# Norms of one half placed beside other work, and the maxima of batch 1 interleaved with the weights of batch 0, in a four-layer stack

**Profile.** How to read it: one execution, slowest core, us unless ns; L and a number is a source line. 1 busy time by engine, 2 the same in 40 slices (tenths; PEclk the granted TensorE clock), 3 DMA queues, 4 the chain that set the end, 5 groups by cost and what they waited for, 6 DMA issues and landing times.

```text
span 1027.3 us, 10953 instructions
## 1 busy us (share of the span) xinstructions
PE 888.3 (86%) x4452; PEld 417.7 (41%) x4452; DVE 518.3 (50%) x702; ACT 463.3 (45%) x691; POOL 46.2 (4%) x39
## 2 busy tenths in 40 slices
PE   3986799989999999876799979988788997877977
PEld 2533344453434445352226237243355444523232
DVE  3377999832422032236534055079369475944242
ACT  3454222444244125242251731666675578513434
POOL 0000000200000000001200000000011001100000
PEclk9899999989899999957897995999889998987999
DMA  9000000000000000200000000000000000000101
GB/s 377 4 1 0 1 0 0 0 1 1 1 0 1 0 1 1 85 37 0 1 1 1 1 0 2 1 1 0 1 1 1 1 0 1 1 0 1 40 2 41
DMA packets 3004, 15.60 MB, mean 15 GB/s; under 512 B 656, under 2 KB 912, under 8 KB 2320
## 3 DMA queue, kind: packets, MB, share of 16 engines
q1 hardware_dynamic: 2816, 12.88, 3.2%
q0 software_dynamic: 144, 2.10, 0.5%
HBM read 12.87 MB, written 2.10 MB: 15 GB/s over the span
## 4 chain that ended last, share of the span: by engine, by line
PE 68%; DVE 17%; ACT 10%; issue 3%; DMA 1%; DVEq 0%; POOLq 0%; SPq 0%; POOL 0%; ACTq 0%
PE ps L390 67%; ACT AR L600 2%; DVE VB L611 2%; DVE AR L1830 1%; DVE AR L1934 1%; DVE AR L1992 1%; DVE AR L1999 1%; DMA CX<-in_ctxT 1%; DVE AR L1995 1%; DVE AR L1987 1%; DVE VB L1695 1%; DVE AR L621 1%; ACT AR L605 1%; DVE AR L488 1%; ACT AR L603 1%
## 5 line engine op out<-in xcount | busy, mean ns | idle before, releaser
L390 PE MATMUL ps<-AR,WA 128*128 128x512 f32 (+3 forms) x808 | 357.9, 605 | 15.1 <-DVE AR L2001 3.6
L390 PEld LDWEIGHTS ps<-AR,WA 128*128 128x128 f32 (+2 forms) x808 | 151.3, 193 | 209.2 <-issue 189.6
L390 PE MATMUL ps<-AR,CN 128*128 128x512 f32 (+3 forms) x336 | 131.6, 649 | 24.0 <-DVE AR L477 12.6
L390 PE MATMUL ps<-AR 128*64 128x128 f32 (+4 forms) x684 | 101.5, 428 | 12.0 <-ACT AR L1578 6.2
L390 PEld LDWEIGHTS ps<-AR,CN 128*128 128x128 f32 (+2 forms) x336 | 45.1, 175 | 85.0 <-issue 41.9
L621 DVE TENSOR_TENSOR AR<-ps,AR 128x512 f32<-128x512 f32 x24 | 16.6, 692 | 118.2 <-ACT AR L605 118.2
L390 PEld LDWEIGHTS ps<-AR 128*64 128x64 f32 (+4 forms) x684 | 53.9, 172 | 54.6 <-issue 18.4
L600 ACT ACTIVATE AR<-ps 77x2048 f32<-77x2048 f32 x24 | 44.0, 1869 | 65.3 <-PE ps L390 65.3
L611 DVE TENSOR_REDUCE VB<-ps 128x16 f32<-128x1232 f32 x32 | 45.4, 1441 | 45.0 <-PE ps L390 45.0
L390 PE MATMUL ps<-KF,AR 32*128 32x77 f32 x1024 | 46.6, 350 | 10.9 <-DVE X L1903 4.9
L1934 DVE SCALAR_TENSOR_TENSOR AR<-AR,VC 128x512 f32<-128x512 f32 x72 | 50.5, 749 | 5.2 <-ACT AR L1526 4.3
(11 more groups left out here) (290 smaller groups left out, 1045.6 us busy)
## 6 DMA issues: line engine op xcount, KB each, us to landing
WA<-in_m SPq DMA_DIRECT2D x1, 2856.0 KB, 9.3
WA<-in_m SPq DMA_DIRECT2D x1, 2560.0 KB, 15.6
X<-in_xT POOLq DMA_DIRECT2D x1, 2048.0 KB, 9.2
WA<-in_m SPq DMA_DIRECT2D x1, 2048.0 KB, 20.6
out<-X SPq DMA_DIRECT2D x4, 512.0 KB, 3.1
WB<-in_m SPq DMA_DIRECT2D x1, 1024.0 KB, 22.4
AR<-in_rows SPq DMA_DIRECT2D x1, 640.0 KB, 9.9
WA<-in_m SPq DMA_DIRECT2D x1, 512.0 KB, 16.4
```

Source lines behind the costliest of these rows:

```text
L390: return nc.tensor.matmul(out, lhsT, rhs, start=first, stop=last)
```

**Old kernel.**

| what | value |
|---|---|
| time, median of 3 runs | 1027.07 us (1023.48 to 1028.34) |
| profiled execution, its own time | 1029.31 us |
| its span | 1027.3 us |
| TensorE (PE) busy | 888.3 us, 86% |
| TensorE weight loads (PEld) busy | 417.7 us, 41% |
| VectorE (DVE) busy | 518.3 us, 50% |
| ScalarE (ACT) busy | 463.3 us, 45% |
| GpSimd (POOL) busy | 46.2 us, 4% |
| mean granted TensorE clock | 0.909 |
| chain that ended last | PE 68%, DVE 17%, ACT 10%, issue 3%, DMA 1% |

**Computes.**

```python
# second layer: queries from x, keys from a context of 77 positions, then self attention over 1024 positions
cross_attended = gelu(attended @ fc1_w.T + fc1_b) @ fc2_w.T + fc2_b
norm_cross = _layernorm(cross_attended, norm3_w, norm3_b)
self_attended = softmax(norm_cross @ norm_cross.T * scale) @ norm_cross
x = norm_F_L + gamma2 * (cross_attended + gamma1 * self_attended)
# third layer: 16 heads over 77 keys, then layer norm
x = layernorm(x + mha(x @ Wq + bq, K, V) @ Wo) * ln_gamma + ln_beta
# last layer: a gated state-space block, then 8 heads over 77 keys
zxbcdt = rms(x, m_norm_w) @ in_proj_w
xBC = silu(conv4(xBC)); y = scan(xh, B, C, dt) + D_skip * xh
h = x + rms(y * silu(z), gnorm_w) @ out_proj_w
out = h + mha(ln(h) @ Wq, ctx @ Wk, ctx @ Wv, mask) @ Wo
```

**Modification.** Three things. In the second layer the maxima of batch 1 are taken one row tile at a time, alternating with the weights of batch 0, and the output projections move between the weights of later units; the third layer's first queries start before the last output projection. In the third layer the squares, roots and scaling of half 0's norm, and the root-mean-square norm that opens the last layer, move into half 1's attention. In the last layer half 0's layer norm goes into the state-space block's second half, and half 1's goes into half 0's attention. Loops over halves are unrolled, and some tiles move to other memory.

```diff
+        TILES = {0: ((0, 2, 0), (2, 3, 2), (3, 5, 0), (5, 6, 2), (6, 8, 0)),
+                 1: ((0, 2, 0), (2, 3, 2), (3, 5, 0), (5, 6, 2), (6, 8, 0)),
+                 2: ((0, 2, 0), (2, 4, 4), (4, 6, 0), (6, 8, 4)),
+                 3: ((0, 2, 0), (2, 4, 4), (4, 6, 0), (6, 8, 4))}
+        DONE = (0, 5, 10, 14, 18)
+        KEEPS = (3, 3, 3, 7)
+        OUTS = (2, 6)
...
+        RT2 = [CV[0][:, b, :] for b in range(B)]
+        SQ2 = XCM[1]
...
+        free = sizes[1]
+        SQL = [WA[:, free + b * DC * T:free + (b + 1) * DC * T].rearrange("p (c t) -> p c t", c=DC) for b in range(B)]
+        RTL = [WA[:, free + (B * DC + b) * T:free + (B * DC + b + 1) * T] for b in range(B)]
+        assert free + (B * DC + B) * T <= sizes[0]
+        XL = [KB[:, b * DC * T:(b + 1) * DC * T].rearrange("p (c t) -> p c t", c=DC) for b in range(B)]
+        QL = [WB[:, b * DC * T:(b + 1) * DC * T].rearrange("p (c t) -> p c t", c=DC) for b in range(B)]
...
+                    if ready and k == 0:
+                        ready(g)
...
+                    if meanwhile and b == 0:
+                        meanwhile(g)
...
+                if then and g == 0:
+                    then()
...
+                        if (j, b, k) in ((1, 0, 0), (1, 0, 3), (1, 1, 1)):
+                            yield "l3", 0, j, (0, 0, 0, 1)[k] if b == 0 else 2
...
+                    if j and b:
+                        yield "l3", 0, j, 3
...
+                if j:
+                    yield "l3", 0, j, 4
...
-                pool.wait_ge(*after(of("x4", b), J))
+                pool.wait_ge(*after(of("y7", b), SUB * J))
...
+            def maxima1(t):
+
+                if t >= 2:
+                    pe.wait_ge(*after("mn", t + 3))
+                for half in range(2):
+                    g = 2 * (t % 2) + half
+                    last = mm(ps[:, 4 + g, :], USR[rows(g), 1, t * P:(t + 1) * P], YSR[rows(g), 1, half * T:(half + 1) * T])
                 last.then_inc(sem("p1"), 1)
...
+            linear(0, 0)
+            pe.wait_ge(*after("ys", B * J))
+            maxima(0, 4)
+            pe.wait_ge(*after("xev", 1))
+            maxima(1, 0)
+            pe.wait_ge(*after("mn", 1))
+            maxima(2, 4)
+            pe.wait_ge(*after("mn", 2))
+            maxima(3, 0)
+            pe.wait_ge(*after("mn", 3))
+            linear(1, 4)
+            pe.wait_ge(*after("mn", 4))
+            turned(0, 0)
+            pe.wait_ge(*after("xev", 2))
+            maxima1(0)
+            maxima1(1)
+            pe.wait_ge(*after("um", 1))
+            weights(0, 0, 0)
+            weights(0, 1, 0)
+            maxima1(2)
+            weights(0, 2, 1)
+            maxima1(3)
+            weights(0, 3, 2)
+            maxima1(4)
+            values(0, 0)
+            weights(0, 4, 3)
+            maxima1(5)
+            weights(1, 0, 5)
+            weights(1, 1, 4)
+            maxima1(6)
+            values(0, 1)
+            weights(1, 2, 6)
+            maxima1(7)
+            den(0)
+            weights(1, 3, 7)
+            turned(1, 4)
+            values(1, 0)
+            weights(1, 4, 8)
+            values(1, 1)
+            pe.wait_ge(*after("um", 2))
+            weights(2, 0, 10)
+            weights(2, 1, 0)
+            den(1)
+            weights(2, 2, 11)
             output(0)
+            weights(2, 3, 12)
+            values(2, 0)
+            weights(3, 0, 13)
+            values(2, 1)
+            weights(3, 1, 14)
+            output(1)
+            den(2)
+            weights(3, 2, 15)
+            weights(3, 3, 16)
+            values(3, 0)
+            output(2)
+            values(3, 1)
+            pe.wait_ge(*after("x2", 2))
+            queries2(0, [0])
             den(3)
-            for n in range(1, 2 * B):
-                output(n)
-
-
+            pe.wait_ge(*after("x2", 6))
+            queries2(0, [1])
+            output(3)
             pe.wait_ge(*after("x2", 4 * B))
...
+            def first_squares(g):
+                for b in BS:
+                    if g == 0:
+                        pe.wait_ge(*after("norm_sqs", NORMS["x3"] + b + 1))
+                        mm(bank(0, 2 + b), cn("mean"), SQ2[b][:, 0, :]).then_inc(sem("norm_ms"), 1)
+                    else:
+                        pe.wait_ge(*after("ra_sqs", b + 1))
+                        mm(bank(0, 2 + b), cn("mean"), SQA[b][:, 0, :]).then_inc(sem("ra_ms"), 1)
+
+            def first_read(g):
+                if g == 1:
+                    pe.wait_ge(*after("norm_ln", NORMS["x3"] + B))
...
-            with pe.Fori(0, J - 1) as j:
-                half_of_layer2(j, lambda b: queries2(j + 1, [b]))
...
+            attn_pe(pe, "a2", 0)
+            output2(0)
+            queries2(1, [0])
+            for b in BS:
+                pe.wait_ge(*after("norm_sum", CENTRED["x3"] + b + 1))
+                mm(bank(b, 0), cn("mean"), SQ2[b][:, 0, :]).then_inc(sem("norm_mean"), 1)
+            queries2(1, [1])
+            pe.wait_ge(*after("norm_xc", CENTRED["x3"] + B))
+            attn_pe(pe, "a2", 1, ready=first_read, meanwhile=first_squares)
+            output2(1)
+            for b in BS:
+                pe.wait_ge(*after("o2", nk(1, 4, 2 * b + 1)))
+            norm_pe(pe, "x3", 1, ST, True)
...
+                elif piece == "l3" and s == 1:
+                    pe.wait_ge(*after(of("iev", 0), 10 * j + 4))
+                    for u in BS:
+                        pe.wait_ge(*after("norm_sum", CENTRED["l3"] + u + 1))
+                        mm(bank(0, 2 + u), cn("mean"), SQL[u][:, 0, :]).then_inc(sem("norm_mean"), 1)
+                elif piece == "l3" and s == 3:
+                    pe.wait_ge(*after(of("iev", 0), 10 * j + XBC + 2))
+                    for u in BS:
+                        pe.wait_ge(*after("norm_sqs", NORMS["l3"] + u + 1))
+                        mm(bank(0, 2 + u), cn("mean"), SQL[u][:, 0, :]).then_inc(sem("norm_ms"), 1)
...
+                    if j and b == 0:
+                        pe.wait_ge(*after("norm_xc", CENTRED["l3"] + B))
...
-            for b in BS:
-                pe.wait_ge(*after(of("x4", b), J))
-            with pe.Fori(0, J) as j:
-                pe.wait_ge(*after("y", j * B))
-                norm_pe(pe, "l3", j, ST, True)
-                lin_pe(pe, "q3_mm", j, w("Wq3", 2), lambda b, c: XC[b][:, c, :], (2, 3), lambda b: pe.wait_ge(*after("norm_xn", NORMS["l3"] + n2(j, b))))
-                for b in BS:
-                    pe.wait_ge(*after("att_q", CHUNKS["a3"] + nk(j, 4, 2 * b + 1)))
-                attn_pe(pe, "a3", j, True)
+                        if mo == 0:
+                            pe.wait_ge(*after(of("sqs", b), j + 1))
+                            for c in range(2):
+                                last = mm(bank(b, 0), cn("ones"), EF[b][:, c, :], c == 0, c == 1)
+                            last.then_inc(sem(of("ms", b)), 1)
+
+
+            def queries3(j, to):
+                for b in BS:
+                    pe.wait_ge(*after("norm_xn", NORMS["l3"] + n2(j, b)))
+                    for mo in range(DC):
+                        for c in range(DC):
+                            last = mm(to(b, mo), feat(w("Wq3", 2), c, mo), XL[b][:, c, :], c == 0, c == DC - 1)
+                        last.then_inc(sem("q3_mm"), 1)
+
+            def second_mean(g):
+                for b in BS:
+                    if g == 0:
+                        pe.wait_ge(*after("norm_sum", CENTRED["l3"] + B + b + 1))
+                        mm(bank(0, 2 + b), cn("mean"), SQL[b][:, 0, :]).then_inc(sem("norm_mean"), 1)
+                    else:
+                        pe.wait_ge(*after("norm_sqs", NORMS["l3"] + B + b + 1))
+                        mm(bank(0, 2 + b), cn("mean"), SQL[b][:, 0, :]).then_inc(sem("norm_ms"), 1)
+
+            def centred(g):
+                if g == 1:
+                    pe.wait_ge(*after("norm_xc", CENTRED["l3"] + 2 * B))
+
+            def output3(j):
                 for b in BS:
                     pe.wait_ge(*after("att_ctx", nchunk("a3", j, 1, b)))
                     for mo in range(DC):
                         for c in range(DC):
                             last = mm(bank(b, mo), feat(w("Wo3", 2), c, mo), ST[b][:, c, :], c == 0, c == DC - 1)
                         last.then_inc(sem("y_mm3"), 1)
+
+            pe.wait_ge(*after(of("x4", 0), J))
+            queries3(0, lambda b, mo: bank(0, 2 * (1 - b) + mo))
+            pe.wait_ge(*after("att_q", CHUNKS["a3"] + 2 * B))
+            pe.wait_ge(*after(of("x4", 1), J))
+            attn_pe(pe, "a3", 0, True, QL, centred, second_mean)
+            output3(0)
+            pe.wait_ge(*after("norm_ln", NORMS["r3"] + B + B))
+            queries3(1, lambda b, mo: bank(b, 2 + mo))
+            pe.wait_ge(*after("att_q", CHUNKS["a3"] + 4 * B))
+            pe.wait_ge(*after("y", B))
+            attn_pe(pe, "a3", 1, True, QL)
+            output3(1)
...
+            def first_roots(g, b):
+                for u in BS:
```

(151 more changed lines are left out.)

157 lines of the change are left out of this document (64 added, 93 removed).

**Effect.** New time over old: 0.9628, so faster.

The changed kernel takes 990.4 us (median of 4 runs, 988.12 to 992.34) against 1026.63 us (4 runs, 1023.48 to 1028.34): 36.2 us less. The medians stand at a ratio of 0.9647; the ratio estimated from the runs is 0.9628, with a 95% interval from 0.9584 to 0.9673.

A forecast was written before the change was run, and what follows sets the result against it. At each changed place a chain between engines, not one full engine, was taken to bound the kernel. Savings of 9 + 3 - 5 + 18 + 7 = 32 us gave 995 us, 984 to 1011 in 8 of 10 cases.

The forecast's parts named there:

- The last layer's norms: Last layer: first norm off the path saves 18 us; second gives 12, costs 5 in attention, 7 saved; state-space block loses 5.
- The third layer: Third layer's step between halves: 16.2 us shrink to about 9.5, half 1's attention loses 5; net 3 saved.
- The second layer's maxima and output projections: Second layer's self attention: batch 1's maxima, about 14 us, hidden under weights growing some 3 us per unit; projections give 3; 9 saved.
- The way to end slower: Inserted waits hold up in-order streams: 15 us lost at 812 to 857, 8 in each attention, maxima gain cancelled; 1033 us.

**Why the prediction was right in the sum, and where its terms were not.**

The main cause of the 36 us is that the last layer's two layer norms no longer stand between other work. With that layer alone put back the kernel took 1012.3 us against 990.4: 21.9 us. The third layer's norm and the second layer's self attention, each put back alone, gave 996.1 and 995.7 us, 5.7 and 5.3 us. The three add up to 32.9 of the 36.2 us; each is known to 2 or 3 us, as the runs of the kernel before that ran beside them had medians from 1026.6 to 1029.1 us.

- **The last layer's norms, predicted 18 and 7 us saved with 5 lost in the state-space block, 20 in all; measured 21.9.** Right in mechanism, and near in size. Between the block's last output matmuls and the attention there were 29.4 us and are 7.6, which is the queries and one wait; the block's second half grew by 4.4 us, the attention that now carries the second norm by 3.8. Two things were not in the reasoning. The clock: with the norms back, four records of a mean took 3.78 us after the wait and 1.88 before it. And a wait of VectorE for GpSimd, 2.3 us, which stood ahead of the first norm because a tile was cleared only after the block's last addition; the change clears it earlier, and that is no part of moving a norm.
- **The third layer, predicted 3 us; measured 5.7.** The mechanism was right, two sizes were off. The step between the halves shrank by 9.5 us, priced at 6.7, and half 1's attention lost 2 to 3 us, priced at 5. TensorE was full there before (busy 53.9 of 55.1 us) and is nearly so now (53.3 of 56.9), with four mean matmuls more, about 3.5 us by an estimate from the 7.03 us of sixteen such records; the granted clock there was 0.82 and is 0.91, and that paid for part of them.
- **The second layer's maxima and output projections, predicted 9 us; measured 5.3.** This term failed, and its own parts (14 hidden, 6 grown, 3 from the projections) add to 11 and not to 9. The trace has 12.7 us between the two points where the row maxima of batch 0 and of batch 1 are applied, which were hidden; the first two units of weights grew from 14.3 us to 22.8, by 8.5 instead of 6. The projections gave next to nothing instead of 3: with them alone put back to the end the kernel took 989.0 us against 990.4, and the stretch behind the first two units 30.7 us against 29.9, since TensorE is nearly full there wherever they stand. What the prediction did not price was a wait for the operands that the change moved behind other matmuls; TensorE stood 2.9 us for it before, and in the change batch 0's maxima are applied 2.9 us sooner after the operands. With the stretch behind the units, 1.0 us longer than before, these come to 6.0 us in the traces.
- **The way to end slower, waits in order that hold up ready work at 1033 us,** was present only as the growth just named, 4.4, 3.8 and 2 to 3 us.

The forecast was 995 us, and 990.4 was measured, inside the range of 984 to 1011. Part of that is luck: the miss on the second layer and that on the third had opposite signs.

What neither the prediction nor the first theories had is how much the alternation carries inside the new order. With the maxima of batch 1 all taken first, but in the new narrow pieces, the kernel took 1012.1 us, 21.7 more, although the old order with its wide pieces loses only 5.3. Giving those weights two sets of banks brought it to 1007.1 us, so 5 to 7 of the 21.7 us are TensorE and ScalarE taking turns on three banks. The rest does not lie in the narrow maxima: alone and first they were applied 32.1 us after their operands, wide ones 30.8. It lies in the weights behind them. On two sets of banks the first two units took 21.5 us, and 14.3 in the old order, with TensorE granted 0.50 of its clock until past 522 us in the one and 1.00 from 510 in the other. An estimate from these rows: TensorE was busy through all 18 us from 504 to 522 at 0.50, which at 1.00 would be 9 us, enough for the 7.2 us of difference. In the changed kernel the clock is 0.90 on average from 486 to 505.7 us and 1.00 from there. Why it stays down through 18 us without idle time when the maxima stand first was not found, so that the clock is the cause of that loss is read from the traces and was not tested by a run. The change thus wins 5.3 us by hiding the maxima, and its narrow pieces without the alternation lost 17 to 22 us against it.

The Trainium skill's page "TensorE: Matmul & The Clock Gate" (Part 3, "Measured speedup vs the span model") states a measured speedup of 3.07 for four 32-row matmuls of 512 columns that run together. This case agrees: sets of four take 1.14 us for eight records at full clock (the first maxima of the changed kernel, at 473.5 us), and eight records of 128-row matmuls half of 7.03, so 3.5 / 1.14 = 3.1.

**What to carry to other kernels.**

Look for norms and other reductions over features that stand alone between two stages: moved beside another stage, they took 9.5, 12.0 and 19.8 us out of the steps where they had stood, and cost 2 to 4 us each in the stretches that took them in. Look too for a small operation of another engine, such as the clearing of a tile, that waits for the end of a stage: one here held up the path by 2.3 us. Count TensorE's matmuls in a stretch before moving work into or within it: where it is nearly full, the place of a matmul was worth under 1 us. When work is cut into narrower pieces so that it can be alternated, the pieces and the alternation belong together: the pieces without the alternation were 11 to 16 us slower than the old order (alternation of wide pieces was not run).

**What the runs showed of the hardware.**

Two profiles of the same code can stand some microseconds apart. The changed kernel and five of its variants have the same order up to batch 0's first maxima, and that reduction began at 474.7, 476.1, 476.9, 477.2, 479.1 and 479.2 us, with a mean granted clock between 430 and 480 us of 0.76, 0.66, 0.73, 0.66, 0.66 and 0.66. That clock does not order all six: 0.66 stands beside 476.1 and beside 479.2. At one and the same addition of VectorE, 425.9 us in the one and 429.0 in the other, they already stood 3.1 us apart. The Trainium skill's page "TensorE: Matmul & The Clock Gate" (Part 1, "What you observe") states that the point at which the full clock comes varies by 500 ns either way from run to run. The traces agree that it varies; the whole difference, gathered over 475 us, was 4.5 us. So a difference of traces needs the timed runs beside it.

TensorE's busy share did not tell its clock: in the run with all maxima first on two sets of banks it was busy 6.00 of 6 us in three windows in a row at 0.50, 12.1 of these 18 us with 32-row matmuls; in the changed kernel the same weights, in turn with the maxima, ran at 1.00 from 492 us. What in the order before them decides that was not found.
